# Self attention: other due times for the next turn's maxima, and the row of maxima some units behind the last of them

## The chip, the cores and the metric

The kernel runs on the 8 cores of one Trainium2 chip. Every core runs the same program on its own share and no core waits for another. The metric is the device time of one execution in microseconds, taken from the slowest core. The median of 3 runs of the kernel before is 1841.92 us (1839.66 to 1843.82).

## What is computed

The reference is two layers of a graph network on 4096 tokens of 128 features: an attention over a random adjacency matrix, a mixture of experts, a second attention with two heads over the same matrix, and last a causal self attention with a feed-forward block. The change lies in that self attention, which in the reference is

```python
sx = jnp.einsum('bsh,ndh->bnsd', x, hl_w) + hl_b[None, :, None, :]
q = jnp.einsum('bnsd,neod->bneso', sx, wq)
k = jnp.einsum('bnsd,nod->bnso', sx, wk)
v = jnp.einsum('bnsd,nod->bnso', sx, wv)
scores = jnp.einsum('bnesd,bntd->bnest', q, k) * d ** 0.5 + causal
att = jax.nn.softmax(scores, axis=-1)
qkv = jnp.einsum('bnest,bntd->bnesd', att, v)
```

with n = 4 heads, e = 4 experts of queries per head, d = 32, and s = t = 4096 tokens. Each core owns 512 of the queries and reads all 4096 keys.

## The kernel before, in words

The stage is `stage_self_attention` (from line 1387). One turn g is one head with one expert (G = 16 turns). In a turn the 4096 keys are taken in 16 units j of two key tiles each (PJ = 16); because of the causal mask unit j has only the core's queries from 32 j upward, so it has 512 - 32 j columns per key tile, and units become shorter and shorter.

For a unit, PE makes the transposed scores of both key tiles and adds the causal mask (`scores`, lines 1701 to 1705, tile `sa_pt`), ACT takes the exponential (line 1760, tile `sa_probs`), an engine takes the rounding rest of the probabilities ("low", line 1634, tile `sa_probs_lo`: DVE for j in DVE_LOWS = 1, 4, 7, 11, POOL for the other twelve), and PE multiplies the values with the probabilities (`values`, line 1716) and with their rest (`values_low`, line 1725), both into `sa_po`. At the end of a turn DVE takes the sums out (line 1798) and PE turns them round by token (line 1735).

The exponential needs each query's maximum beforehand. For that a ring of RING = 21 items per turn runs one turn ahead, through two buffers of `sa_pm`: 20 maxima (KB: for each of the 4 query tiles the key blocks that it sees), each a matmul of 512 columns on PE (line 1688) and a reduction on DVE (line 1777, or line 1782 with the causal mask), and item 20, the row. With the last maximum DVE also joins the partial maxima into a column and bounds and rounds it (lines 1787, 1789, 1791, semaphore `mcol`). For the row PE waits for that (line 1682), turns the column into a row by four small matmuls (line 1684), and DVE writes the row, negated, into `QS[MR:KR, g]` (line 1772), from where the next turn's scores subtract it. The first scores of a turn wait for that copy (line 1699). A ring item waits on PE for the reduction two items earlier, which frees its buffer (line 1680).

The order of all this on PE and on DVE is one list, `plan` (lines 1647 to 1661). Every entry has a due time in units; PE and DVE each walk through the sorted list and issue what is theirs, strictly in that order. `at_share` turns a share of a turn's work into a due time in units (a unit counts its columns plus UNIT_FIXED). POOL and ACT go by units. The ring of turn 0 is issued as a whole ahead of turn 0 (the prologue).

Of the kernel before, what the change touches and what calls it, by code (L numbers as in the profile page):

```python
# [611 lines left out]
def build(nc, a, out):  # L612

    with ExitStack() as top:
        k = Core(nc, top)
        k.lone = k.sb(top, "lone", [P, NT], BF16)
        stage_constants(k, a["x"])
        with ExitStack() as ctx:
            g = Gat(k, ctx)
            stage_gat_vectors(k, g, a)  # L620
            stage_gat(k, g, a["adjT"])
        with ExitStack() as mid:
            gm = Graph(k, mid)
            with ExitStack() as ctx:
                gm.stage_first(k, ctx)
                Y = k.sb(ctx, "moe_Y", [P, NT, D], F32)
                YT = k.sb(ctx, "moe_YT", [P, N], F32)
                stage_moe(k, gm, a, Y, YT)
            stage_graph_attention(k, gm, a)
        with ExitStack() as ctx:  # L630
            SX = k.sb(ctx, "sa_SX", [P, OT_N, D], F32)
            MIX = k.sb(ctx, "sa_MIX", [P, OT_N, D], F32)
            stage_self_attention(k, a, SX, MIX)
            stage_feed_forward(k, a, SX, MIX)
        stored = k.sem("stored")
        with nc.Block() as block:
            @block.sync
            def _(sp):
                sp.dma_start(out.rearrange("(t p) f -> p t f", p=P), k.X[:, 0::CORES]).then_inc(stored, 16)
                sp.wait_ge(stored, 16)  # L640
# [746 lines left out]
def stage_self_attention(k, a, SX, MIX):  # L1387
# [13 lines left out]
    PJ = NT // 2  # L1401
# [1 line left out]
    PSL = 4  # L1403
    LAG = 2
    LAG_LOW = 2
    RING_SHARE = 0.92
    UNIT_FIXED = 200
    DVE_LOWS = (1, 4, 7, 11)
    with ExitStack() as outer:
# [190 lines left out]
        with ExitStack() as ctx:  # L1600
# [16 lines left out]
            KB = [(t, w) for t in range(OT_N) for w in range(2 * (t + 1))]  # L1617
            RING = len(KB) + 1
# [23 lines left out]
            def at_share(share):  # L1642

                spent = np.concatenate([[0], np.cumsum([OWN - 2 * j * QSTEP + UNIT_FIXED for j in range(PJ)])])
                return float(np.interp(share * spent[-1], spent, np.arange(PJ + 1)))

            def turn_plan(g):

                plan = []
                for j in range(PJ):  # L1650
                    plan += [(j, "scores", g, j), (j + 1.0, "low", g, j), (j + LAG + 0.3, "values", g, j), (j + LAG_LOW + 0.35, "values_low", g, j)]
                end = PJ - 1 + LAG_LOW + 0.35
                plan += [(end + 0.1, "sums_out", g, 0), (end + 1.6, "by_token", g, 0), (end + 1.7, "results", g, 0)]
                if g + 1 < G:
                    plan += [(at_share((i + 0.5) / RING * RING_SHARE), "ring", g + 1, i) for i in range(RING)]
                return [(at + g * PJ, *rest) for at, *rest in plan]

            plan = [(-1, "ring", 0, i) for i in range(RING)]
            for g in range(G):
                plan += turn_plan(g)  # L1660
            plan = [p[1:] for p in sorted(plan, key=lambda p: p[0])]
# [465 lines left out]
```

## Time and profile before

| | |
|---|---|
| median of 3 runs | 1841.92 us |
| the profiled execution | 1842.04 us |
| span of its slowest core (core 1) | 1840.2 us |
| spans of all cores | 1831.2 to 1840.2 us |
| self attention's 16 turns | from about 1468 to 1793 us of the span |

The profile gives, for the slowest core, the busy time of each engine: PE (TensorE matmuls), PEld (its weight loads), DVE (VectorE), ACT (ScalarE), POOL (GpSimd). A line names the code line, the engine, the operation, and output <- input by the program's names. Times within the span are in us from its start. Of the rows, the views by time have the start first and then the duration.

### The profile page before, as it was taken

The numbers are of one execution on the slowest core, as the hardware profiler recorded it, in microseconds if no ns is written. First come the engines' busy times: TensorE is split into PE (matmuls) and PEld (weight loads), VectorE is DVE, ScalarE is ACT, GpSimd is POOL, SyncE is SP. The second block draws the span as 40 slices with busy tenths as digits, with TensorE's granted clock in tenths as the row PEclk, the third lists the DMA queues.
The fourth block names the chain that finished last, engine by engine and source line by source line (L and its number), as shares of the span: only waits on it lengthen the run. The fifth ranks groups of instructions, "written<-read, shape, count | busy, mean of one in ns | idle before, by whom it ended". The sixth has DMA issues, their size and how long they took to land. (4 is left out here: it accounts for less than half of the span.)

```text
span 1840.2 us, 36639 instructions; the slowest of 8 cores (1831.2 to 1840.2 us)
## 1 busy us (share of the span) xinstructions
PE 1618.0 (88%) x13628; PEld 1028.4 (56%) x13628; DVE 1392.5 (76%) x2623; ACT 1113.6 (61%) x1903; POOL 1235.9 (67%) x1026
## 2 busy tenths in 40 slices
PE   2688888888897989999999999999997699999982
PEld 2588888887644444444444444444554366666661
DVE  4599999997577877777777877787304788888865
ACT  0155444455485766788888888888884444454441
POOL 0298888886342056788888888888982366666660
PEclk9999999999798999999999999999998799999995
DMA  6655555520122012232323232322001400000000
GB/s 188 219 175 177 178 179 181 176 92 17 54 92 63 25 41 95 95 104 87 104 88 104 81 104 84 110 84 93 2 2 33 108 1 1 1 1 1 1 1 11
DMA packets 49961, 149.67 MB, mean 81 GB/s; under 512 B 10197, under 2 KB 14357, under 8 KB 49654
## 3 DMA queue, kind: packets, MB, share of 16 engines
q1 hardware_dynamic: 49206, 145.75, 25.5%
q8 instruction: 107, 1.75, 0.4%
q0 software_dynamic: 576, 1.57, 0.4%
q14 instruction: 72, 0.59, 0.1%
HBM read 141.86 MB, written 0.26 MB: 77 GB/s over the span
## 5 line engine op out<-in xcount | busy, mean ns | idle before, releaser
L1089 POOL TENSOR_TENSOR ga_probs_lo<-ga_probs,ga_probs_hi 128x512 f16<-128x512 f32 x512 | 628.6, 1236 | 157.0 <-ACT ga_probs_hi L1240 142.7
L1108 DVE CUSTOM_DVE_ANT_0 ga_junk<-ga_pm,ga_nm 128x1024 bf16<-128x1024 f32 x256 | 311.8, 1218 | 119.9 <-PE ga_pm L1285 116.4
L370 POOL TENSOR_TENSOR gat_logits<-gat_logits,gat_nm 128x512 f32<-128x512 f32 x240 | 315.0, 1345 | 97.9 <-DVE gat_logits L409 97.9
L1240 ACT ACTIVATE ga_probs_hi<-ga_probs 128x512 f16<-128x512 f32 x512 | 323.3, 631 | 47.9 <-ACT ga_probs L1236 1.5
L1236 ACT ACTIVATE ga_probs<-ga_pt 128x512 f32<-128x512 f32 x512 | 299.7, 585 | 83.7 <-PE ga_pt L1332 81.7
L512 PE MATMUL gat_po<-gat_V,gat_probs 128*128 128x129 f32 x2048 | 281.9, 289 | 35.2 <-ACT gat_probs L469 35.2
L1634 POOL TENSOR_TENSOR sa_probs_lo<-sa_probs 128x1024 f16<-128x1024 f32 (+2 forms) x192 | 216.7, 1142 | 125.5 <-ACT sa_probs L1760 125.0
L469 ACT ACTIVATE gat_probs<-gat_logits,gat_f2s 128x512 f32<-128x512 f32 x256 | 181.4, 722 | 179.5 <-POOL gat_logits L370 131.7
L512 PEld LDWEIGHTS gat_po<-gat_V,gat_probs 128*128 128x128 f32 x2048 | 251.5, 197 | 48.4 <-ACT gat_probs L469 43.2
L1760 ACT ACTIVATE sa_probs<-sa_pt 128x1024 f32<-128x1024 f32 (+15 forms) x256 | 159.7, 625 | 177.8 <-PE sa_pt L1705 176.3
L1332 PEld LDWEIGHTS ga_pt<-identb,ga_nm 128*128 128x128 bf16 x2048 | 158.6, 97 | 123.4 <-issue 1.7
L1332 PE MATMUL ga_pt<-identb,ga_nm 128*128 128x128 bf16 x2048 | 198.7, 219 | 0.0
L1327 PE MATMUL ga_pt<-ga_qA,ga_kA 128*128 128x512 f16 x512 | 196.5, 384 | 1.4 <-DVE ga_Z L1183 0.5
L1342 PE MATMUL ga_poA<-ga_probs_hi,ga_V 128*128 128x512 f16 x512 | 195.1, 381 | 1.6 <-ACT ga_probs_hi L1240 1.4
L1329 PE MATMUL ga_pt<-ga_qB,ga_kB 66*128 66x512 f16 x512 | 195.9, 383 | 0.0
L409 DVE SCALAR_TENSOR_TENSOR gat_logits<-gat_pr,gat_f2s,gat_rows 128x512 f32<-128x512 f32 x256 | 179.4, 737 | 6.4 <-ACT gat_probs L469 3.8
L566 DVE TENSOR_SCALAR gat_nm<-gat_adj 128x1024 bf16<-128x1024 int32 x128 | 146.4, 1146 | 18.7 <-DMA gat_adj<-in_adjT 18.6
L609 DVE TENSOR_SCALAR ga_nm<-ga_adj 128x1024 bf16<-128x1024 int32 x128 | 139.9, 1098 | 7.9 <-PE ga_pt L1332 7.6
L1355 PE MATMUL ga_poB<-ga_probs_lo,ga_V 128*32 128x512 f16 x1024 | 137.4, 383 | 0.0
L1688 PE MATMUL sa_pm<-sa_KS,sa_QS 96*128 96x512 f16 x320 | 126.0, 397 | 11.0 <-PEq L1474 7.5
L1777 DVE TENSOR_REDUCE sa_mx<-sa_pm 128x1 f32<-128x512 f32 x192 | 127.4, 686 | 10.8 <-PE sa_pm L1688 7.6
L1357 PE MATMUL ga_poB<-ga_probs_lo,ga_V 128*1 128x512 f16 x512 | 134.8, 379 | 0.0
(346 smaller groups left out, 2803.8 us busy)
## 6 DMA issues: line engine op xcount, KB each, us to landing
gat_adj<-in_adjT SPq DMA_DIRECT2D x128, 512.0 KB, 4.1
ga_adj<-in_adj SPq DMA_DIRECT2D x128, 512.0 KB, 3.5
in2T<-in_inlayer2T SPq DMA_DIRECT2D x1, 2048.0 KB, 11.0
sa_KS<-sa_khi SPq DMA_DIRECT2D x16, 128.0 KB
sa_QS<-sa_qhi POOLq DMA_DIRECT2D x8, 128.0 KB, 3.8
sa_KS<-sa_klo SPq DMA_DIRECT2D x8, 128.0 KB
sa_causA<-in_causal_rows SPq DMA_DIRECT2D x1, 512.0 KB
sa_QS<-sa_qlo POOLq DMA_DIRECT2D x4, 128.0 KB, 4.6
```

The costliest lines, as they stand in the source:

```text
L370: pool.tensor_tensor(L[:, u % LS], L[:, u % LS], NM[:, c % 2, j], ALU.add).then_inc(masked_pool, 1)
L469: nc.scalar.activation(Pr[:, u % PSL], L[:, u % LS], ACT.Exp, bias=g.f2s[:, 0, j:j + 1]).then_inc(probs, 1)
L512: mm = nc.tensor.matmul(po[:, c % 2, t, 0:D + 1], Pr[:, u % PSL, t * P:(t + 1) * P], g.V[:, j, :], start=(j == 0 and t % 2 == 0), stop=Fal ...
L1089: pool.tensor_tensor(Pl[:, n % HSL], Pr[:, n % PSL], Ph[:, n % HSL], ALU.subtract).then_inc(lows, 1)
L1108: dve.tensor_tensor_reduce(junk[:], pm[:, i % 2], NM[c % 2][:, q // 4, keys], 1.0, -2 * BIG, ALU.add, ALU.max, mx[:, c % 2, h, q // 4, q % ...
L1236: nc.scalar.activation(Pr[:, n % PSL], pt[:, n % 2], ACT.Exp).then_inc(probs, 1)
L1240: nc.scalar.activation(Ph[:, n % HSL], Pr[:, n % PSL], ACT.Copy).then_inc(highs, 1)
L1327: nc.tensor.matmul(pt[:, n % 2], kA[:, h, j * P:(j + 1) * P], qA[:, h, queries], start=True, stop=False, skip_group_check=True)
L1329: nc.tensor.matmul(pt[:, n % 2], kB[0:KB, h, j * P:(j + 1) * P], qB[0:KB, h, queries], start=False, stop=False, skip_group_check=True)
L1332: mm = nc.tensor.matmul(pt[:, n % 2, t * P:(t + 1) * P], NM[c % 2][:, t, j * P:(j + 1) * P], k.identb[:], start=False, stop=(t == CT - 1), ...
L1342: nc.tensor.matmul(poA[:], V[:, j, h, 0:2 * DH], Ph[:, n % HSL], start=(j == 0), stop=(j == NT - 1), skip_group_check=True)
L1634: eng.tensor_tensor(Pl[:, u % PSL, :, o:OWN], Pr[:, u % PSL, :, o:OWN], high(u, o), ALU.subtract).then_inc(done, 1)
```

## The change

The constant RING_SHARE goes. The 20 maxima of the next turn get due times of their own, from a share of -0.04 (which `at_share` now turns into a time ahead of the turn's start) over a width of 0.88 of the turn's work. The row gets a due time of its own, the share 0.94.

```diff
-    RING_SHARE = 0.92
+    FIRST_SHARE = -0.04
+    MAX_SHARE = 0.88
+    ROW_SHARE = 0.94
...
             def at_share(share):
 
                 spent = np.concatenate([[0], np.cumsum([OWN - 2 * j * QSTEP + UNIT_FIXED for j in range(PJ)])])
+                if share < 0:
+                    return at_share(share + 1) - PJ
                 return float(np.interp(share * spent[-1], spent, np.arange(PJ + 1)))
...
                 if g + 1 < G:
-                    plan += [(at_share((i + 0.5) / RING * RING_SHARE), "ring", g + 1, i) for i in range(RING)]
+                    plan += [(at_share(FIRST_SHARE + (i + 0.5) / len(KB) * MAX_SHARE), "ring", g + 1, i) for i in range(len(KB))]
+                    plan += [(at_share(ROW_SHARE), "ring", g + 1, RING - 1)]
```

Worked out, the due times in units of the turn are, for example:

| ring item | before | after |
|---|---|---|
| maximum 0 | 0.23 | -0.59 |
| maximum 1 | 0.70 | 0.28 |
| maximum 13 | 7.32 | 6.75 |
| maximum 14 | 7.99 | 7.42 |
| maximum 15 | 8.72 | 8.11 |
| maximum 17 | 10.28 | 9.61 |
| maximum 18 | 11.14 | 10.42 |
| maximum 19, with the column | 12.06 | 11.29 |
| the row | 13.08 | 14.16 |

Unchanged are scores j at j, low j at j + 1.0, values j at j + 2.3 and values low j at j + 2.35, the sums at 17.45 and their turn by token at 18.95.

## Rows read from the trace of the kernel before

**Rows 1.** The page, busy time: us (share of the span), number of instructions.

```profile
PE 1618.0 (88%) x13628; PEld 1028.4 (56%) x13628; DVE 1392.5 (76%) x2623; ACT 1113.6 (61%) x1903; POOL 1235.9 (67%) x1026
```

**Rows 2.** Busy time by stretch, one turn: each engine, PE's granted clock, DMA share, GB/s.

```profile
1529.08:1549.44 20.36, 18.78 (x161) 12.70 (x162) 17.92 (x40) 9.99 (x16) 13.60 (x12) 1.00 0.01 2
```

**Rows 3.** Waits, 1490 to 1790 us: who for whom, us in total, times, longest.

```profile
PEld sa_pm L1684 <- DVE sa_mx L1782: 19.6, 14, 1.4
PE sa_pm L1684 <- DVE sa_mh L1791: 18.6, 14, 1.3
...
PEld sa_po L1725 <- DVE sa_probs_lo L1634: 3.2, 14, 0.2
```

**Rows 4.** Order of time, PE, seam of two turns: start, us, what, [idle before].

```profile
1542.60 0.38 PE L1688 MATMUL sa_pm<-sa_KS,sa_QS 96*128 96x512 f16 x1
...
1544.50 0.43 PE L1725 MATMUL sa_po<-sa_probs_lo,sa_Vh 128*65 128x288 f16 x2
1544.77 0.38 PE L1688 MATMUL sa_pm<-sa_KS,sa_QS 96*128 96x512 f16 x1
1544.99 0.33 PE L1701 MATMUL sa_pt<-sa_QS,sa_KS 97*128 97x192 f16 x2
...
1546.07 0.38 PE L1688 MATMUL sa_pm<-sa_KS,sa_QS 96*128 96x512 f16 x1
...
1546.67 0.28 PE L1701 MATMUL sa_pt<-sa_QS,sa_KS 97*128 97x128 f16 x2
...
1547.40 0.25 PE L1701 MATMUL sa_pt<-sa_QS,sa_KS 97*128 97x96 f16 x2
...
1549.02 0.38 PE L1684 MATMUL sa_pm<-sa_ident,sa_mh 128*1 128x128 f16 x4 [1.32 <-DVE sa_mh L1791]
...
1549.51 0.30 PE L1725 MATMUL sa_po<-sa_probs_lo,sa_Vh 128*65 128x160 f16 x2
1549.65 0.22 PE L1701 MATMUL sa_pt<-sa_QS,sa_KS 97*128 97x64 f16 x2
...
1549.77 0.29 PE L1716 MATMUL sa_po<-sa_probs,sa_Vb 128*97 128x128 bf16 x2
...
1550.31 0.60 PE L1701 MATMUL sa_pt<-sa_QS,sa_KS 97*128 97x512 f16 x2
```

**Rows 5.** Order of time, DVE, the same seam.

```profile
1543.70 0.75 DVE L1634 TENSOR_TENSOR sa_probs_lo<-sa_probs 128x576 f16<-128x576 f32 x1
1544.37 2.11 DVE L1777 TENSOR_REDUCE sa_mx<-sa_pm 128x1 f32<-128x512 f32 x3
1546.48 0.69 DVE L1782 CUSTOM_DVE_ANT_0 sa_junk<-sa_pm,sa_causAb 128x512 bf16<-128x512 f32 x1
...
1547.10 0.49 DVE L1634 TENSOR_TENSOR sa_probs_lo<-sa_probs 128x320 f16<-128x320 f32 x1
1547.50 0.68 DVE L1782 CUSTOM_DVE_ANT_0 sa_junk<-sa_pm,sa_causAb 128x512 bf16<-128x512 f32 x1
...
1548.70 0.17 DVE L1791 CAST sa_mh<-sa_mc 128x4 f16<-128x4 f32 x1
1549.44 0.68 DVE L1772 TENSOR_SCALAR sa_QS<-sa_pm 1x512 f16<-1x512 f32 x1 [0.57 <-PE sa_pm L1684]
```

**Rows 6.** Order of time, POOL, the same seam.

```profile
1547.49 1.15 POOL L1634 TENSOR_TENSOR sa_probs_lo<-sa_probs 128x256 f16<-128x256 f32 x2 [0.47 <-ACT sa_probs L1760]
```

**Rows 7.** Order of time, lows of POOL and DVE: last turn, and one other turn.

```profile
1776.00 1.89 POOL L1634 TENSOR_TENSOR sa_probs_lo<-sa_probs 128x1024 f16<-128x1024 f32 x1 [1.13 <-ACT sa_probs L1760]
...
1776.00 4.45 POOL L1634 TENSOR_TENSOR sa_probs_lo<-sa_probs 128x1024 f16<-128x1024 f32 x2 [1.13 <-ACT sa_probs L1760]
...
1776.82 2.09 DVE L1634 TENSOR_TENSOR sa_probs_lo<-sa_probs 128x960 f16<-128x960 f32 x1 [0.45 <-ACT sa_probs L1760]
...
1533.88 1.15 DVE L1634 TENSOR_TENSOR sa_probs_lo<-sa_probs 128x960 f16<-128x960 f32 x1
```

## The prediction

> Names: within a turn the unit j is a pair of key tiles; "maximum i" (0 to 19) is the i-th maximum of the next turn (one matmul of line 1688 and the DVE reduction behind it), "the row" is item 20 (four small matmuls of line 1684 and the DVE copy of line 1772), "low j" is the rounding rest of unit j (line 1634; DVE makes it for j = 1, 4, 7, 11, POOL for the others) and "values low j" the PE matmuls that read it. A prime marks the next turn.
>
> **What bounds the kernel now.** I read in this order: busy shares of the page, busy time by turn, the waits of self attention, then the seam between two turns in order of time. PE has the largest busy share of the whole [rows 1], but a share is no bound; the change touches only the sixteen turns of self attention, 15 of which carry items of a next turn. These turns repeat exactly: 20.36 us each, PE 18.78 busy, DVE 17.92, at a granted clock of 1.00 [rows 2]. So what one seam gains or loses is multiplied by 15. The waits say where PE stands still: in 14 recorded seams its weight load for the row waits 19.6 us on the last maximum, and its first matmul 18.6 us [rows 3], that is 1.40 and 1.33 us a turn. Everything else of PE's waits is small (values low 7 behind DVE: 3.2 us in all, 0.23 a turn). The order of time shows the chain: PE finishes scores 13 at about 1547.55, DVE starts maximum 19 only at 1547.50, then makes three small column operations of which the cast starts at 1548.70, and PE starts the row at 1549.02 [rows 4, 5]. PE is in-order, so values 11, values low 11, scores 14 and 15 and the next turn stand behind that wait.
>
> **The change part by part.** No instruction is added, removed or resized; the plan that sets the order on PE and DVE is re-timed. No DMA moves, and the queues of SP, POOL and ACT keep their order.
>
> (a) *Maxima one slot earlier.* Spacing stays (0.88/20 against 0.92/21 of a turn), the start moves by 0.04 of a turn. Working the due times out from the formula, maximum i+1 comes where maximum i was, nearly everywhere, and maximum 0 goes ahead of scores 0 of the turn (due at -0.59). In the body of a turn this is the same queue with other names, and costs nothing: a masked and a plain maximum both take DVE about 0.61 us from start to start [rows 5]. Three places differ: maximum 14 falls behind values low 5, maximum 15 falls behind scores 8 and behind low 7 on DVE, maximum 18 falls behind values low 8.
>
> (b) *The row.* It moves from directly behind scores 13 to behind scores 14 (due 14.16), while maximum 19 moves from behind scores 12 to behind scores 11. Between the two stand now values 9 to 11 with their lows and scores 12 to 14. That covers the 1.40 us, if nothing in between waits on DVE too.
>
> (c) *What is late next.* On DVE, low 11 (due 12.00) stood ahead of maximum 19 (12.06); now maximum 19 is due at 11.29, so low 11 stands behind it and behind the three small operations that hang on it. On PE, values low 11 (13.35) stands ahead of the row (14.16). So PE's wait moves from the row to values low 11. I walk the seam with intervals of the rows.
>
> Up to maximum 18: PE's slot for a maximum is 0.22 (1544.77 to 1544.99) [rows 4]. Maximum 14 starts one slot sooner, 1542.60 - 0.22 = 1542.38. DVE takes it 0.41 later (as 1546.07 to 1546.48), at 1542.79; low 7 follows 0.61 later at 1543.40 (before 1543.70, so PE's 0.23 wait for it goes), maximum 15 another 0.67 later at 1544.07, its buffer is free at 1544.76 [rows 4, 5]. Maximum 17 needs that buffer: about 1544.82, where maximum 16 stood at 1544.77 before. What low 7 gains is thus lost on the ring of two buffers. From there the old way between those two places (1544.77 to 1546.07, 1.30 us) less one slot and less scores 11 (about 0.20) is 0.88: maximum 18 at 1545.70.
>
> DVE: maximum 18 at 1546.11, maximum 19 at 1546.72, the cast 1.20 behind that (1547.50 to 1548.70) at 1547.92, low 11 at 1548.01 to 1548.09, and 0.49 long [rows 5]: done at 1548.50 to 1548.58.
>
> PE: scores 12 at 1545.70 + 0.60 + 0.22 + 0.20 = 1546.72; scores 13 at + 0.73 - 0.21 = 1547.24; values low 11 wanted at about 1547.6. It gets its data at about 1548.55: a wait of 1.0 us where the row's was 1.4. Then scores 14 (+0.14) 1548.69, the row (+0.12) 1548.81, DVE's copy of the row (+0.42, 0.68 long) until 1549.91, and scores 0', which need that copy, at 1549.97. PE alone would be there at 1549.88 (row slot 0.31, then 0.54 as from 1549.77 to 1550.31, and one slot of 0.22 for maximum 0'). Before, scores 0' started at 1550.31 [rows 4]: 0.34 us sooner, with maximum 0' already behind it, and from there the next turn's body is the old one. So 1.40 us is taken away, but 1.0 comes back at values low 11 and about 0.1 at scores 0'.
>
> (d) *The unseen cost: low 11 beside POOL.* In the seam of before DVE starts low 11 at 1547.10, when POOL is idle; POOL's lows 12 and 13 start at 1547.49, 1.15 us for the two [rows 5, 6]. In the new order DVE asks at 1548.0, in the middle of them: POOL's low 12 comes 0.82 behind scores 12, at 1547.54, and ends near 1548.15. The trace shows what such a meeting costs, in the last turn: the 128x960 low took DVE 2.09 us where it takes 1.15 otherwise, since POOL's 128x1024 low was running (1776.00 to 1777.89) [rows 7]. Taking 1.15 from its end at 1778.91, it began to move 0.13 us before POOL's recorded end, and ahead of POOL's next low, which then took 4.45 - 1.89 = 2.56. So a waiting DVE goes first when POOL changes instruction. Here that is at 1548.15 - 0.13 = 1548.02: a delay of 0 to 0.1. The other end: DVE asks just after low 13 has begun and waits it out, about 0.5. I take the first, 0.04, since the walk puts the request at the change or some 0.1 before low 13 begins. By the Trainium skill, "SBUF — State Buffer", section "SBUF: two separate sides", whichever of a two-input DVE operation and a GpSimd operation starts first holds their shared port pair for its whole instruction, and the other one blocks; the rows of the last turn agree (2.09 against 1.15), and by that rule the second end would hold if POOL's low 13 were first, which makes the 1844.7 us of the first rival below.
>
> *Sum.* 0.34 - 0.04 = 0.30 us a seam, 15 seams: 4.5 us. The profiled execution took 1842.04 us (span 1840.2), the median of the runs 1841.92. 1842.04 - 4.5 = 1837.5 us, 0.25% less. The errors of the walk (three hand-offs of some 0.05 each, and the order of a few units) I estimate at 0.15 us a seam: 1835 to 1840. Turn 0 begins at a lower clock, and its maximum 0 now lies in the prologue's wait for the row; worth a few tenths at most.
>
> **The rivals.**
> *Low 11 meets POOL's low 13 (slower side).* If DVE's request comes after about 1548.1, low 11 begins at 1548.02 + 0.51 = 1548.53 instead of 1548.04, PE leaves values low 11 at about 1549.07, the row is at 1549.33, DVE's copy ends at 1550.43 and scores 0' start at 1550.49: 0.18 later than before, 15 x 0.18 = 2.7 us, 1844.7 us. It decides on about 0.1 us, and would tip to over 0.2% if the walk is also 0.07 too kind. For it: the two requests are that close, in every turn alike. Against it: the waiting DVE went first in the last turn.
> *The whole wait goes.* If low 11 were there when PE wants it, 15 x 1.4 = 21 us would go: 1821 us. Against it: the DVE queue has low 11 behind maximum 19 and the cast; and DVE is already busy 17.92 of 20.36 us. Only if DVE ran far ahead of PE could it be so, and two buffers forbid that.
> *Nothing comes of it:* the row chain through scores 0' costs some 0.3 more than I have, and the time stays at 1842.
>
> **How the numbers follow.** Forecast 0.60, low 13 first 0.24, the whole wait 0.05, nothing 0.11. Some 0.2% (3.7 us) is about what a measurement of this kernel can tell from no change. The forecast's 4.5 us lies just beyond that, so its 0.60 splits into 0.37 faster and 0.23 same. With the whole wait that gives faster 0.42. Same: 0.23, 0.11 and 0.14 of the blocked case, 0.48. Slower: 0.10. The range takes in both sides of the POOL meeting and the walk's errors, 1833.5 to 1845.5; it leaves out the whole wait.
>
> **What would show it.** Right: a turn of about 20.06 us; PE's waits no longer at line 1684 but at line 1725 on DVE's low, near 1.0 us a turn; low 11 starting right behind the cast, DVE's 128x320 low at 0.49 to 0.6 us; a small wait of scores 0' on line 1772. The 0.23 wait for low 7 gone, a small wait of a maximum on its buffer in its place. If low 13 was first, DVE's 128x320 low lasts near 1.0 us. Wrong altogether: PE does not wait at line 1725, or a new wait appears in the body of the turn, at the maxima themselves.

## The result, and the profile after

The changed kernel is slower: the ratio of its runs to those of the kernel before is 1.0092, 95% interval 1.0074 to 1.011 (medians 1862.53 and 1842.87 us, 4 runs each). Runs in which the cores of one die were slow at a lower granted clock are left out of every ratio in this document, but not of the medians. Its profiled execution took 1855.88 us, span 1854.1 on core 1; 1837.5 was forecast. The page of the profile, busy time, beside [rows 1]:

```profile
PE 1633.0 (88%) x13628; PEld 1031.0 (56%) x13628; DVE 1396.4 (75%) x2623; ACT 1114.6 (60%) x1903; POOL 1236.4 (67%) x1026
```

PE has the same instructions and 15 us more busy time; no share tells more than that. The code lines moved by 2 to 5: 1682 to 1688 are now 1687 to 1693, 1725 is 1730, 1772 is 1777, and the three column operations 1787, 1789 and 1791 (joining, bounding, and the cast to 16 bits) are 1792, 1794 and 1796; in the experiments the lines move by a few again. PE's waits in self attention, 1490 to 1790 us (who for whom, us in total, times, longest), beside [rows 3]:

```profile
PEld sa_po L1730 <- DVE sa_probs_lo L1636: 21.8, 14, 1.6
PE sa_po L1730 <- DVE sa_probs_lo L1636: 19.3, 14, 1.4
...
PEld sa_pm L1693 <- DVE sa_mx L1782: 6.3, 25, 0.3
```

The wait for the row is gone. In its place PE waits for low 11: not 1.40 us a turn, as at the row before, but 21.8 / 14 = 1.56. DVE copies the row once a turn, so the difference of two starts of the copy is the length of a turn. First the kernel before (order of time, DVE: the copy of the prologue and that of the last seam), then the changed one:

```profile
1467.76 0.68 DVE L1772 TENSOR_SCALAR sa_QS<-sa_pm 1x512 f16<-1x512 f32 x1 [0.77 <-PE sa_pm L1684]
...
1773.35 0.68 DVE L1772 TENSOR_SCALAR sa_QS<-sa_pm 1x512 f16<-1x512 f32 x1 [0.57 <-PE sa_pm L1684]
```

```profile
1465.87 0.68 DVE L1777 TENSOR_SCALAR sa_QS<-sa_pm 1x512 f16<-1x512 f32 x1 [0.77 <-PE sa_pm L1689]
...
1508.46 0.68 DVE L1777 TENSOR_SCALAR sa_QS<-sa_pm 1x512 f16<-1x512 f32 x1 [0.84 <-PE sa_pm L1689]
1529.23 0.68 DVE L1777 TENSOR_SCALAR sa_QS<-sa_pm 1x512 f16<-1x512 f32 x1 [0.84 <-PE sa_pm L1689]
...
1570.77 0.68 DVE L1777 TENSOR_SCALAR sa_QS<-sa_pm 1x512 f16<-1x512 f32 x1 [0.83 <-PE sa_pm L1689]
1594.00 0.68 DVE L1777 TENSOR_SCALAR sa_QS<-sa_pm 1x512 f16<-1x512 f32 x1 [0.84 <-PE sa_pm L1689]
...
1785.88 0.68 DVE L1777 TENSOR_SCALAR sa_QS<-sa_pm 1x512 f16<-1x512 f32 x1 [0.84 <-PE sa_pm L1689]
```

Most turns take 20.77 us where they took 20.36; some take 23.23. From the prologue's copy to the last one it is 320.01 us against 305.59, 14.4 more: 15 x 0.41 = 6.2, three long turns at 2.46 more each = 7.4, and 0.8 in the first turn. Busy time by stretch shows what a long turn is (columns as in [rows 2]; a usual stretch and one with a long turn):

```profile
1529.08:1549.44 20.36, 18.73 (x156) 12.34 (x155) 18.45 (x39) 9.84 (x16) 13.59 (x12) 1.00 0.01 2
...
1569.80:1590.16 20.36, 20.16 (x139) 12.46 (x140) 16.20 (x32) 8.85 (x13) 11.27 (x10) 0.83 0.00 1
```

The mean granted clock is 0.83 in that stretch; in the kernel before it is 1.00 in all the turns between the first and the last. In stretches of 1 us, around the start of that turn:

```profile
1569.00:1570.00 1.00, 0.01 (x1) 0.02 (x1) 0.90 (x3) 0.00 (x0) 0.51 (x2) 1.00 0.00 0
...
1571.00:1572.00 1.00, 1.00 (x13) 0.50 (x11) 0.81 (x2) 0.23 (x1) 0.50 (x2) 0.99 0.00 0
1572.00:1573.00 1.00, 1.00 (x9) 0.66 (x8) 0.56 (x3) 0.65 (x1) 0.00 (x0) 0.50 0.00 0
...
1579.00:1580.00 1.00, 1.00 (x12) 0.83 (x11) 0.66 (x3) 0.00 (x0) 0.24 (x1) 1.00 0.00 0
```

PE stood still until 1570 (it waited for low 11), worked again at 1.00 for some two microseconds, and then ran at 0.50, the lower level of 1.2 GHz, until about 1578.8. The clock falls after the wait, and the fall costs 2.46 us. By the copies' starts each core had two to four such turns among its 15; before, no core had one.

So there are two new costs. The first shows in the seam in order of time (start, us, what), beside [rows 4 to 6]:

```profile
1545.83 0.38 PE L1693 MATMUL sa_pm<-sa_KS,sa_QS 96*128 96x512 f16 x1
...
1546.25 0.69 DVE L1787 CUSTOM_DVE_ANT_0 sa_junk<-sa_pm,sa_causAb 128x512 bf16<-128x512 f32 x1 [0.19 <-PE sa_pm L1693]
...
1546.86 0.69 DVE L1787 CUSTOM_DVE_ANT_0 sa_junk<-sa_pm,sa_causAb 128x512 bf16<-128x512 f32 x1
...
1547.59 0.18 DVE L1792 TENSOR_REDUCE sa_mc<-sa_mx 128x4 f32<-128x32 f32 x1
1547.67 1.08 POOL L1636 TENSOR_TENSOR sa_probs_lo<-sa_probs 128x256 f16<-128x256 f32 x2 [0.72 <-ACT sa_probs L1765]
1547.81 0.49 DVE L1794 TENSOR_SCALAR sa_mc<-sa_mc 128x4 f32<-128x4 f32 x1
1548.34 0.43 DVE L1796 CAST sa_mh<-sa_mc 128x4 f16<-128x4 f32 x1
1548.68 0.48 DVE L1636 TENSOR_TENSOR sa_probs_lo<-sa_probs 128x320 f16<-128x320 f32 x1
...
1549.21 0.33 PE L1730 MATMUL sa_po<-sa_probs_lo,sa_Vh 128*65 128x160 f16 x2 [1.38 <-DVE sa_probs_lo L1636]
...
1549.58 0.38 PE L1689 MATMUL sa_pm<-sa_ident,sa_mh 128*1 128x128 f16 x4
...
1550.00 0.69 DVE L1777 TENSOR_SCALAR sa_QS<-sa_pm 1x512 f16<-1x512 f32 x1 [0.84 <-PE sa_pm L1689]
...
1550.83 0.59 PE L1706 MATMUL sa_pt<-sa_QS,sa_KS 97*128 97x512 f16 x2
```

The order is the one that was walked: maximum 18, maximum 19, the column, low 11, values low 11, scores 14, the row, the copy, scores 0'. But the bounding operation of four columns takes 0.49 us and the cast 0.43, while POOL makes its lows 12 and 13 (1547.67 to 1548.75). Low 11 itself, for which the prediction feared such a meeting, takes 0.48.

### The profile page after: what moved, and what is told of

It is laid out like the page before. It is cut to its first block and busy times, and to the rows that moved or that the text cites. A ratio compares the mean times of both kernels' runs of the same rounds, so it can differ in the third digit from the quotient of the medians.

```text
span 1854.1 us, 36639 instructions; the slowest of 8 cores (1843.2 to 1854.1 us)
## 1 busy us (share of the span) xinstructions
PE 1633.0 (88%) x13628; PEld 1031.0 (56%) x13628; DVE 1396.4 (75%) x2623; ACT 1114.6 (60%) x1903; POOL 1236.4 (67%) x1026
## 5 line engine op out<-in xcount | busy, mean ns | idle before, releaser
L609 DVE TENSOR_SCALAR ga_nm<-ga_adj 128x1024 bf16<-128x1024 int32 x128 | 135.6, 1065 | 6.9 <-PE ga_pt L1332 6.6
L1693 PE MATMUL sa_pm<-sa_KS,sa_QS 96*128 96x512 f16 x320 | 130.6, 411 | 10.6 <-PEq L1476 7.5
```

## The experiments

Theory A: the column operations on DVE, not low 11, meet POOL's lows (both run at the same time, and DVE's take longer) and lose 0.54 us a turn; the wait of PE that grows by it lets the clock fall. The rival: the new order itself costs the time. Two more questions go with them: what each half of the change does alone, and whether a longer wait of PE makes the clock fall in the old order too.

**POOL held back.** The changed kernel, and POOL begins low 12 behind DVE's cast.

```diff
+                        if u % PJ == 12 and u // PJ + 1 < G:
+                            pool.wait_ge(mcol, 3 * (u // PJ + 2))
                         if u % PJ not in DVE_LOWS:
                             low(pool, u, lows_pool)
```

> The changed kernel, and POOL begins low 12 only when DVE's cast of the column is done. Theory A (the three small column operations on DVE meet POOL's lows 12 and 13, which costs 0.54 us a turn, and PE's longer wait at values low 11 then lets the granted clock fall in some turns): the bounding operation takes 0.17 to 0.21 instead of 0.49 us, the cast 0.17 instead of 0.43, PE waits about 1.0 us at values low 11, no turn at 0.83 of the clock, a turn of about 20.1 us, 1836 to 1840 us. Rival (the new order itself costs it: low 11 behind the column, maximum 0 ahead of the turn, whatever POOL does): a turn of about 20.7 us, some turns at the lower clock, over 1850 us.

Measured: ratio to the kernel before 0.9985 (0.9974 to 0.9995). Groups of instructions on DVE (count | busy us, mean ns) and waits, 1490 to 1770 us:

```profile
L1796 DVE TENSOR_SCALAR sa_mc<-sa_mc 128x4 f32<-128x4 f32 x13 | 2.2, 171 | 0.5
L1798 DVE CAST sa_mh<-sa_mc 128x4 f16<-128x4 f32 x13 | 2.2, 170 | 0.4
```

```profile
POOL sa_probs_lo L1636 <- DVE sa_mh L1798: 17.2, 13, 1.3
PEld sa_po L1732 <- DVE sa_probs_lo L1636: 12.7, 13, 1.0
```

The operations are back at 0.17 us, PE's wait is 12.7 / 13 = 0.98, turns are 20.18 to 20.20 us on all cores (about 20.1 was expected), and no turn fell to the lower clock. With DVE's and PE's order as in the changed kernel, 0.58 us a turn and all the falls are gone. The rival is out. What is left, 0.17 us a turn less than before, is little more than half of the 0.30 forecast.

**The same in the kernel before** (control: only POOL's wait, in the old order).

> The kernel before, with nothing but the wait of POOL's low 12 for DVE's cast (control for the first experiment). Theory A: in the old order the column operations hardly meet POOL (0.21 against 0.17 us), so the wait takes away some 0.04 us a turn: a turn of 20.3 to 20.36 us, 1841 to 1843 us, ratio 0.999 to 1.000. Rival (holding POOL back is a gain of its own, for instance by the lows meeting less elsewhere, and says nothing on the changed order): a turn of 20.2 us or less, as in the first experiment.

Measured: ratio 0.9992 (0.9979 to 1.0004), turns of 20.31 to 20.32 us. Groups on DVE, 1490 to 1770 us:

```profile
L1791 DVE TENSOR_SCALAR sa_mc<-sa_mc 128x4 f32<-128x4 f32 x14 | 2.4, 170 | 0.5
L1793 DVE CAST sa_mh<-sa_mc 128x4 f16<-128x4 f32 x14 | 2.4, 170 | 0.5
```

Holding POOL back is worth 0.04 us a turn in the old order and 0.58 in the new one. In the old order there was hardly a meeting to take away.

**The row alone.** The kernel before, the row at 0.94, the maxima as they were.

```diff
+    ROW_SHARE = 0.94
...
-    plan += [(at_share((i + 0.5) / RING * RING_SHARE), "ring", g + 1, i) for i in range(RING)]
+    plan += [(at_share((i + 0.5) / RING * RING_SHARE), "ring", g + 1, i) for i in range(len(KB))]
+    plan += [(at_share(ROW_SHARE), "ring", g + 1, RING - 1)]
```

> The kernel before with the row alone moved behind scores 14 (share 0.94); the maxima stay, so low 11 stays ahead of maximum 19 on DVE. Theory A: values low 11 does not wait, PE waits about 1.0 us at the row, the bounding operation keeps its 0.21 us, the clock holds; scores 0 of the next turn wait for DVE's copy of the row and start some 0.1 us sooner than before: 1838 to 1841 us. Rival (the late row is what costs, through the copy that the next turn's scores need): 1846 us or more.

Measured: ratio 1.001 (0.9998 to 1.0023), turns of 20.46 to 20.47 us, the clock at 1.00. Waits, and groups on DVE, 1490 to 1770 us:

```profile
PEld sa_pm L1686 <- DVE sa_mx L1784: 14.8, 13, 1.1
```

```profile
L1793 DVE CAST sa_mh<-sa_mc 128x4 f16<-128x4 f32 x13 | 4.2, 323 | 0.4
L1791 DVE TENSOR_SCALAR sa_mc<-sa_mc 128x4 f32<-128x4 f32 x13 | 2.8, 212 | 0.5
```

The wait at the row falls to 14.8 / 13 = 1.14 us, and yet the turn is 0.11 longer. Theory A's 1838 to 1841 us was a miss, by 0.2 to 0.4 us a turn, and the rival's 1846 is not reached either (1842 x 1.001 = 1844). Theory A had left the cast at 0.17, and here it takes 0.32. The seam in order of time (POOL, DVE, PE; the kernel's slowest core) shows the rest:

```profile
1545.47 1.50 POOL L1635 TENSOR_TENSOR sa_probs_lo<-sa_probs 128x256 f16<-128x256 f32 x3 [0.47 <-ACT sa_probs L1762]
...
1546.68 0.32 DVE L1793 CAST sa_mh<-sa_mc 128x4 f16<-128x4 f32 x1
...
1548.40 0.59 PE L1703 MATMUL sa_pt<-sa_QS,sa_KS 97*128 97x512 f16 x2 [0.21 <-DVE sa_QS L1774]
```

Scores 14 no longer stand behind the wait for the row, so POOL makes low 14 right behind lows 12 and 13, until 1546.97, and now the cast meets it. From the end of the cast to scores 0' it is 1548.40 - 1547.00 = 1.40 us; before it was 1550.31 - 1548.87 = 1.44 [rows 4, 5]. Of the 0.26 us that PE no longer waits at the row, 0.21 come back as a wait of scores 0' for the copy of the row: the chain from the cast through the row and its copy to scores 0' is only those 0.04 shorter. The cast's 0.15 us more, less the 0.04, are the 0.11 by which the turn is longer. So the later row alone gains next to nothing, because scores 0' stand at the end of the same chain.

**The maxima alone.** The changed kernel, and the row one spacing behind the last maximum, as before.

```diff
-    ROW_SHARE = 0.94
+    ROW_SHARE = FIRST_SHARE + 20.5 / 20 * MAX_SHARE
```

> The changed kernel's spread of the maxima, with the row one spacing behind the last maximum (behind scores 12) as in the kernel before. Theory A: the bounding operation meets POOL's low 12 (0.49 us), the cast finds POOL free (0.17), PE waits about 1.6 us at the row, a turn of about 20.7 us, and the granted clock falls in some turns as in the changed kernel: 1848 to 1860 us. Rival (the earlier maxima are harmless, it is the row's place): 1842 us or less.

Measured: ratio 1.007 (1.0054 to 1.0085), 1856.04 us, turns of 20.91 to 20.93. Groups on DVE, and waits, 1490 to 1770 us:

```profile
L1794 DVE TENSOR_SCALAR sa_mc<-sa_mc 128x4 f32<-128x4 f32 x13 | 6.3, 488 | 0.5
...
L1796 DVE CAST sa_mh<-sa_mc 128x4 f16<-128x4 f32 x13 | 2.2, 170 | 0.4
```

```profile
PEld sa_pm L1689 <- issue: 20.3, 13, 1.6
PE sa_pm L1689 <- DVE sa_mh L1796: 19.3, 13, 1.5
```

As expected only the bounding operation meets POOL, since low 13 comes later, behind the row. PE waits 20.3 / 13 = 1.56 us, now at the row again. The earlier maxima are the half that costs the time. The meeting is 0.49 - 0.17 = 0.32 us of the 0.56 by which a turn is longer than before; what makes up the rest was not traced. The falls of the clock are fewer than in the changed kernel, none to two on a core.

**A longer wait in the old order.** The kernel before, with one reduction more, its result unused, ahead of the column operations.

```diff
+            spare = k.sb(ctx, "sa_spare", [P, G], F32)
...
                         if i == RING - 2:
+                            if g >= 1:
+                                dve.tensor_reduce(spare[:, g:g + 1], causA[:, 0:CW], AX.X, ALU.max)
                             dve.wait_ge(reduced, u + 1)
```

> The kernel before with one more reduction of 512 columns (about 0.6 us, its result unused) between the last maximum and the column operations, in 15 turns; order and POOL stay. Theory A (a longer wait of PE is enough to let the clock fall): PE's wait at the row grows from 1.4 to 2.0 us, turns of 20.96 us, and some or most turns fall to a lower clock at about 2.5 us each: 1858 to 1885 us. Rival (the clock falls because of the changed order, not of the wait's length): 15 x 0.6 = 9 us and no more, about 1851 us, clock 1.00.

Measured: ratio 1.0096 (1.008 to 1.0112), 1860.63 us. Waits (1490 to 1770 us), groups on DVE, and the copies' starts:

```profile
PEld sa_pm L1685 <- issue: 25.6, 14, 1.8
```

```profile
L1792 DVE TENSOR_SCALAR sa_mc<-sa_mc 128x4 f32<-128x4 f32 x14 | 2.4, 170 | 0.5
```

```profile
1660.79 0.68 DVE L1773 TENSOR_SCALAR sa_QS<-sa_pm 1x512 f16<-1x512 f32 x1 [0.57 <-PE sa_pm L1685]
1684.03 0.69 DVE L1773 TENSOR_SCALAR sa_QS<-sa_pm 1x512 f16<-1x512 f32 x1 [0.57 <-PE sa_pm L1685]
1704.82 0.68 DVE L1773 TENSOR_SCALAR sa_QS<-sa_pm 1x512 f16<-1x512 f32 x1 [0.57 <-PE sa_pm L1685]
```

The added operation takes the bounding one past POOL's lows (0.17) and lengthens PE's wait to 25.6 / 14 = 1.83 us; a turn is 20.79 us, 0.43 more, and some are 23.24, three to five on a core. In the old order and without a meeting, the clock falls as in the changed kernel. The rival's 1851 us is out: the fall goes with the length of PE's wait.

**Low 11 ahead of the column.** The changed kernel with low 11 on DVE between maximum 19 and the column operations; POOL is free.

```diff
                         if i == RING - 2:
+                            if g >= 1:
+                                low(dve, (g - 1) * PJ + 11, lows_dve)
                             dve.wait_ge(reduced, u + 1)
...
-                            if i in DVE_LOWS:
+                            if i in DVE_LOWS and not (i == 11 and g + 1 < G):
```

> The changed kernel, with low 11 on DVE between the last maximum and the three column operations; POOL is free to meet them. Theory A: PE waits about 0.35 us at values low 11 and about 1.0 at the row instead of 1.56 in one piece; the column operations still meet POOL (0.3 to 0.45 us each), so the turn stays near 20.4 us, but with no wait as long as 1.5 us no turn falls to a lower clock: 1841 to 1845 us. Rival (the clock falls because of the meeting with POOL or of the new order as such): turns of 23 us remain, over 1850 us.

Measured: ratio 0.9989 (0.9977 to 1.0001), turns of 20.26 to 20.28, none at a lower clock. Groups on DVE, and waits, 1490 to 1770 us:

```profile
L1798 DVE CAST sa_mh<-sa_mc 128x4 f16<-128x4 f32 x14 | 6.0, 429 | 0.5
L1796 DVE TENSOR_SCALAR sa_mc<-sa_mc 128x4 f32<-128x4 f32 x13 | 4.8, 366 | 0.4
```

```profile
PEld sa_pm L1689 <- issue: 9.7, 14, 0.7
...
PEld sa_po L1730 <- DVE sa_probs_lo L1636: 4.6, 13, 0.4
```

The operations still meet POOL (0.37 and 0.43 us), but PE's wait is now in two pieces, 0.69 us at the row (1.0 was expected) and 0.35 at values low 11, and the clock holds. Meeting and fall are thus two things: this kernel has the meeting without the fall, the kernel with the added reduction the fall without the meeting.

**All three.** Low 11 ahead of the column, POOL's low 12 behind it, and the bound and the cast in one operation.

```diff
...
-                            dve.tensor_scalar(c, c, -M16_MAX, M16_MAX, ALU.max, ALU.min).then_inc(mcol, 1)
-                            dve.wait_ge(mcol, 3 * g + 2)
-                            dve.tensor_copy(mh[:, g % 2], c).then_inc(mcol, 1)
+                            dve.tensor_scalar(mh[:, g % 2], c, -M16_MAX, M16_MAX, ALU.max, ALU.min).then_inc(mcol, 1)
...
```

> The changed kernel with low 11 ahead of the column operations, the bound and the cast in one operation that writes the 16-bit column at once, and POOL's low 12 behind it. Theory A: the chain from maximum 19 to the row is shorter by one operation (0.2 to 0.25 us) and by low 11, PE waits 0.3 us at values low 11 and 0.2 at the row, POOL's late lows 12 and 13 cost up to 0.3: a turn of 19.9 us, no fall of the clock, 15 x 0.45 = 7 us less than before, 1835 us. Rival (the turn is bound elsewhere, DVE's load or the copy of the row): 20.2 us as in the first experiment, 1839 to 1841 us.

Measured: ratio 0.9954 (0.9938 to 0.9969), 1835.38 us in the median, turns of 19.75 to 19.76 us. Waits, 1490 to 1770 us:

```profile
PEld sa_pm L1695 <- DVE sa_mx L1784: 6.7, 27, 0.3
PEld sa_po L1723 <- DVE sa_OT L1805: 5.9, 13, 0.5
PEld sa_po L1732 <- DVE sa_probs_lo L1636: 5.0, 14, 0.4
```

PE no longer waits at the row; 0.61 us a turn is gone against the kernel before. This version is 0.3 to 0.6% faster than the kernel before. With POOL held back alone the new order had gained 0.17 us a turn; how the other 0.44 divide between the place of low 11 and the one operation less is not shown, and no run has the one operation less in the old order.

## Why the prediction was wrong

By its own steps:

- *(a), maxima one slot earlier: right.* Beside the walk, shifted by 0.09 us (maximum 16 at 1543.75 in this trace), maximum 17 was due at 1544.91 and came at 1544.92, maximum 18 at 1545.79 and 1545.83, maximum 19 on DVE at 1546.81 and 1546.86. The 0.23 us wait at values low 7 is gone, the small one of a maximum on its buffer is there (6.3 us in all; before, PE's weight load waited 2.6 us in all for a buffer).
- *(b) and (c), the wait moves from the row to values low 11: right in place, wrong in size.* It was to be 1.0 us; it is 1.56. The experiment with POOL held back has the 0.98.
- *(d), the unseen cost, is the step that failed first.* It looked for the meeting with POOL at low 11 and set it at 0.04 us. Two operations ahead of low 11 met POOL first: the bounding one +0.28, the cast +0.26. The mechanism was in the prediction, on the wrong instruction. I had taken the 1.20 us from maximum 19 to the cast out of a seam in which POOL's lows start together with maximum 19 (1547.49 and 1547.50) [rows 5, 6] and are nearly over when the bound comes. In the new order they start 0.81 us behind it (1547.67 and 1546.86), right in the column, and I carried the interval over as if it were DVE's alone. The trace of before had a row for this, the bounding operation by its line (duration min/median/max in ns):

```profile
L1789 DVE TENSOR_SCALAR sa_mc<-sa_mc x16: 170/214/218, 1466.6 to 1772.4; 128x4 f32<-128x4 f32 x16
```

  170 ns in the prologue, where POOL is idle, 214 beside POOL. A small operation whose median is above its minimum was the sign that the column meets POOL too; with POOL held back in the old order it takes 170 ns in the mean. The Trainium skill, "SBUF — State Buffer", section "SBUF: two separate sides", has this beside the two-input operations that I quoted: DVE operations in a two-port performance mode take the same lock. The trace agrees in so far as the bounding operation and the cast stretch beside POOL (0.49 and 0.43 us), while the reduction ahead of them does not (0.18 to 0.19 us in both kernels); which mode they run in no run here shows.
- *The sum.* 0.30 us less a turn was forecast, 0.41 more was measured: 0.54 of the difference of 0.71 is the meeting. The remaining 0.13 to 0.17 fits two hand-offs, which are the same with POOL held back: the row starts 0.20 us behind scores 14 where I had 0.12, and scores 0' start 0.14 to 0.15 us behind the end of the copy where I had 0.06.
- *The clock is the second step that failed: the sum has no term for it.* [Rows 2] showed 1.00 with a wait of 1.40 us in every turn, and I asked only whether the wait would become shorter; where the meeting made it 1.56 us instead, the clock fell. Three long turns cost 7.4 of the 14.4 us. From the last copy to the end it is 68.2 us (1785.88 to 1854.1) against 66.9 (1773.35 to 1840.2), and the last turn, which no later copy bounds, has a fourth fall on this core: the granted clock is 0.50 from about 1787 to 1794 us.
- *The rivals.* The slower one, POOL's low 13 ahead of low 11, had the right neighbours and the wrong instruction; it gave 1844.7 us, and 15 x 0.41 = 6.2 us alone would have been 1848. The whole wait never went, as argued.

## What to carry to other kernels

A chain of tiny operations is only as short as the work beside it on other engines allows: before an interval is carried to another place, ask of every operation in it what the other engines do beside it there, and look whether its median is above its minimum. When a wait is moved, its new length matters twice, once for itself and once for what the clock does behind it. Where one engine's queue holds several things that another engine waits for, put them in the order in which that engine wants them: low 11 ahead of the column split the one wait of 1.56 us into 0.35 and 0.69. And when a wait is moved to a later place, follow the chain behind it to its end: the later row alone gained nothing, as the next turn's scores then waited for the copy of the row.

## What the runs showed of the hardware

- DVE's bounding operation and cast on 128x4 elements take 0.17 us alone and up to 0.49 and 0.43 beside a POOL low of 128x256 or 128x192, though they touch none of its data; the 128x32 reduction stays at 0.18 to 0.19.
- Behind the first turn, the granted clock held at 1.00 in the turns of the kernels in which PE's longest wait in the seam was 1.40 (before), 1.14, 0.98 or 0.69 us. It fell to 0.50 (in the changed kernel for some seven microseconds), in some turns and not in others, where that wait was 1.56 or 1.83 us; with 1.56 at the row (the maxima alone) it fell less often than with 1.56 at values low 11. What decides between the turns stays open, as does why the time of the changed kernel spreads (1855.88 to 1863.54 us): the number of such turns differs by core.
